# Curvature layer of a four-layer image kernel: four accumulating DMAs per chunk, and a new order of evictions, clips and derivatives

## The diff under test

- Three more sums of a chunk are formed by accumulating DMAs from GpSimd's queue: `uxx += uxy2` (before: a subtraction on VectorE), `ux += uy2` (before: a multiply-add), and `u += uxx`, the update (before: a multiply-add). The factors and signs that these operations held move into other operations: -2, -1, 0.01 and the coefficients in `scl`. The DMA that was there adds the other way round (`uy2 += ux2`).
- The edge columns of a chunk are copied in the next chunk, between its second and third product, once the update's DMA has landed.
- The five clips of the next chunk stand between the products instead of in one run, and K is computed before H.
- ScalarE evicts one derivative after each of five named functions, and the functions and the splits have a new order.
- The derivatives are formed in the order uxy, uy, ux, uyy, uxx (before: uyy, uxy, uy, ux, uxx).
- The first step of a channel stands outside the loop over the steps. A few memsets are added at the start.

```diff
-DVE_OPS = ["uxx_term", "uyy_term", "cross_term", "uxx_uyy", "det", "h_num", "h", "k", "clip_h", "clip_k",
-           "sum", "update", "edges"]
-ACT_OPS = ["uxy2", "uy2", "ux2", "den_k", "ln_h", "pow_h", "ln_k", "ln_h2", "inv_h", "inv_k"]
-COPIES_BY = [0, 0, 1, 1, 2, 2, 3, 4, 4, 5]
-SPLITS = {0: [(0, 2)], 1: [(0, 3)], 2: [(0, 4)], 3: [], 4: []}
-SPLITS_BEHIND = {2: [(1, 0)], 3: [(1, 1)]}
+DVE_OPS = ["uxx_term", "uyy_term", "uxx_uyy", "cross_term", "k", "clip_k", "h", "clip_h", "sum"]
+ACT_OPS = ["ux2", "uy2", "uxy2", "den_k", "ln_h", "ln_k", "pow_h", "inv_k", "ln_h2", "inv_h"]
+CLIPS = ["ux", "uxy", "uy", "uyy", "uxx"]
+EVICT_AFTER = {k: ["uy2", "uxy2", "ln_h", "pow_h", "ln_h2"] for k in range(3)}
+EVICT_AFTER[3] = ["ux2", "uy2", "uxy2", "den_k", "ln_k", "pow_h", "inv_h"]
+EVICT_AFTER[4] = ["ux2", "inv_k", "ln_h2"]
+HIGH_AFTER = {(0, "uy2"): 2, (0, "inv_h"): 3, (1, "den_k"): 3, (2, "pow_h"): 3, (4, "ux2"): 2}
+LOW_AFTER = {(0, "clips"): 2, (1, "clips"): 2, (1, "k"): 3, (2, "clips"): 3, (4, "uxx_term"): 2}
...
             if op == "uxy2":
-                act.wait_ge(dve_done, dve_at("det", g, c - 1))
+                act.wait_ge(det, added_at(g, c - 1))
             elif op == "uy2":
-                act.wait_ge(h_sum, sum_at(g, c - 1))
+                act.wait_ge(h_num, added_at(g, c - 1))
             elif op == "ux2":
-                act.wait_ge(dve_done, dve_at("h_num", g, c - 1))
+                act.wait_ge(h_sum, added_at(g, c - 1))
...
     @block.gpsimd
+        def chunk(g, c, k):
+            planes = slice(0, PLANES[k])
+            ux, uxx = (der[slot[k]][n][:, planes, :] for n in ("ux", "uxx"))
+            pool.wait_ge(dve_done, dve_at("uyy_term", g, c))
+            pool.sem_inc(terms_ready, 1)
+            pool.dma_start(uy2[:, planes, :], ux2[:, planes, :], accum_op=ALU.add).then_inc(h_sum, 16)
+            pool.wait_ge(dve_done, dve_at("uxx_uyy", g, c))
+            pool.wait_ge(act_done, act_at("uxy2", g, c))
+            pool.sem_inc(terms_ready, 1)
+            pool.dma_start(uxx, uxy2[:, planes, :], accum_op=ALU.add).then_inc(det, 16)
+            pool.wait_ge(dve_done, dve_at("cross_term", g, c))
+            pool.wait_ge(h_sum, added_at(g, c))
+            pool.sem_inc(terms_ready, 1)
+            pool.dma_start(ux, uy2[:, planes, :], accum_op=ALU.add).then_inc(h_num, 16)
+            pool.wait_ge(dve_done, dve_at("sum", g, c))
+            pool.sem_inc(terms_ready, 1)
+            pool.dma_start(inner(k), deriv(k, "uxx"), accum_op=ALU.add).then_inc(updated, 16)
...
     @block.vector
             dve.wait_ge(squared, split_at(g, c))
             dve.wait_ge(clipped, clip_at("uxx", g, c))
             nc.vector.scalar_tensor_tensor(out=y2, in0=y2, scalar=1.0, in1=uxx,
                                            op0=ALU.add, op1=ALU.mult).then_inc(dve_done, 1)
+            low("uxx_term")
             nc.vector.scalar_tensor_tensor(out=x2, in0=x2, scalar=1.0, in1=uyy,
                                            op0=ALU.add, op1=ALU.mult).then_inc(dve_done, 1)
-            dve.wait_ge(product, split_at(g, c))
-            nc.vector.scalar_tensor_tensor(out=ux, in0=ux, scalar=scl[:, 6:7], in1=uxy, ...)
-            nc.vector.tensor_tensor(uxx, uxx, uyy, ALU.mult).then_inc(dve_done, 1)
-            for ahead_by, k2 in SPLITS[k]: ... split_lo(g, s + ahead_by, k2)
-            dve.wait_ge(act_done, act_at("uxy2", g, c))
-            nc.vector.tensor_tensor(uxx, uxx, q, ALU.subtract).then_inc(dve_done, 1)
-            clips(g, s + (k + 1) // KINDS, (k + 1) % KINDS)
-            dve.wait_ge(h_sum, sum_at(g, c))
-            nc.vector.scalar_tensor_tensor(out=ux, in0=x2, scalar=scl[:, 1:2], in1=ux,
-                                           op0=ALU.mult, op1=ALU.add).then_inc(dve_done, 1)
-            dve.wait_ge(act_done, act_at("inv_h", g, c))
-            nc.vector.tensor_tensor(ux, ux, gg, ALU.mult).then_inc(dve_done, 1)
-            dve.wait_ge(act_done, act_at("inv_k", g, c))
-            nc.vector.scalar_tensor_tensor(out=uxx, in0=uxx, scalar=scl[:, 0:1], in1=uy, ...)
-            clip(ux, scl[:, 5:6], scl[:, 4:5]).then_inc(dve_done, 1)
-            clip(uxx, scl[:, 3:4], scl[:, 2:3]).then_inc(dve_done, 1)
-            for ahead_by, k2 in SPLITS_BEHIND.get(k, []): ... split_lo(g, s + ahead_by, k2)
-            gradient(g, c + 1, (k + 1) % KINDS)
-            add_and_clip(nc, uxx, uxx, ux, -1.0, 1.0).then_inc(dve_done, 1)
-            nc.vector.scalar_tensor_tensor(out=inner(k), in0=uxx, scalar=0.01, in1=inner(k),
-                                           op0=ALU.mult, op1=ALU.add).then_inc(dve_done, 1)
-            nc.vector.tensor_copy(u[k][:, :, 1:W + 1:W - 1], u[k][:, :, 2:W:W - 3]).then_inc(dve_done, 1)
+            if not first:
+                edges(g, c - 1, (k - 1) % KINDS)          # waits for updated
+            nc.vector.scalar_tensor_tensor(out=uxx, in0=uxx, scalar=-1.0, in1=uyy, ...)
+            clip_derivs(g, s1, k1, ["ux"])
+            dve.wait_ge(product, split_at(g, c))
+            nc.vector.scalar_tensor_tensor(out=ux, in0=ux, scalar=-2.0, in1=uxy, ...)
+            clip_derivs(g, s1, k1, ["uxy"])
+            low("clips")
+            clip_derivs(g, s1, k1, ["uy", "uyy"])
+            dve.wait_ge(det, added_at(g, c))
+            dve.wait_ge(act_done, act_at("inv_k", g, c))
+            nc.vector.scalar_tensor_tensor(out=uxx, in0=uxx, scalar=scl[:, 6:7], in1=uy, ...)
+            low("k")
+            clip(uxx, scl[:, 3:4], scl[:, 2:3]).then_inc(dve_done, 1)
+            clip_derivs(g, s1, k1, ["uxx"])
+            dve.wait_ge(h_num, added_at(g, c))
+            dve.wait_ge(act_done, act_at("inv_h", g, c))
+            nc.vector.scalar_tensor_tensor(out=ux, in0=ux, scalar=scl[:, 7:8], in1=gg, ...)
+            clip(ux, scl[:, 5:6], scl[:, 4:5]).then_inc(dve_done, 1)
+            add_and_clip(nc, uxx, uxx, ux, -0.01, 0.01).then_inc(dve_done, 1)
+            gradient(g, c + 1, k1)
```

More of the change, by code:

```diff
@@ L757 @@
     "ux": ("S", 8, {-1: -1, 1: 1}),
+    "uyy": ("DD", 64, {-2: 1, -1: 4, 0: 6, 1: 4, 2: 1}),
     "uxx": ("SS", 64, {-2: 1, 0: -2, 2: 1}),
@@ L833, in layer2 @@
     coef = sb("coef", [ROWS, 2])
-    scl = sb("scl", [ROWS, 7])
+    scl = sb("scl", [ROWS, 8])
     cst = sb("cst", [ROWS, 4])
@@ L837, in layer2 @@
     zeros = g2[:].rearrange("p a w -> p (a w)")[:, 0:C * B * WP // 128]
-    stage = [der[0]["ux"], der[0]["uy"]]
+    stage = [der[0]["uyy"], der[0]["uxy"]]
     coef_in, mats_in, coef_abs, setup = sem("coef_in"), sem("mats_in"), sem("coef_abs"), sem("setup")
@@ L849, in layer2 @@
     clipped, product, squared, mixed = sem("clipped"), sem("product"), sem("squared"), sem("mixed")
-    strip_sum, h_sum, h_terms = sem("strip_sum"), sem("h_sum"), sem("h_terms")
+    h_sum, h_num, det, updated = sem("h_sum"), sem("h_num"), sem("det"), sem("updated")
+    edged, sum_ready, terms_ready = sem("edged"), sem("sum_ready"), sem("terms_ready")
     D, A = len(DVE_OPS), len(ACT_OPS)
@@ L862, in clip_at, with edges_at, added_at @@
     def clip_at(name, g, c):
-        return g * (CHUNKS * NDER) + c * NDER + (NAMES.index(name) + 1)
+        return g * (CHUNKS * NDER) + c * NDER + (CLIPS.index(name) + 1)
     def act_at(op, g, c):
         return g * (CHUNKS * A) + c * A + (ACT_OPS.index(op) + 1)
-    def sum_at(g, c):
+    def edges_at(g, c):
+        return g * CHUNKS + c + KINDS + 1
+    def added_at(g, c):
         return g * (CHUNKS * 16) + (c * 16 + 16)
@@ L939, in _ @@
                          stencils[m].rearrange("p n q -> p (n q)")).then_inc(mats_in, 16)
-        sp.wait_ge(setup, 15)
+        sp.wait_ge(setup, 23)
         for r in (0, H + 1):
@@ L961, in exchange @@
                 return
-            sp.wait_ge(dve_done, dve_at("edges", g, s * KINDS + k))
+            sp.wait_ge(edged, edges_at(g, s * KINDS + k))
             if k == 0:
@@ L988, in channel @@
                 for k in ks:
-                    sp.wait_ge(dve_done, dve_at("update", g, (STEPS - 1) * KINDS + X_AT[k][1]))
+                    sp.wait_ge(edged, edges_at(g, (STEPS - 1) * KINDS + X_AT[k][1]))
                     load(x_buffer[k], k, g, x_in[k], inside)
@@ L1019, in _ @@
     def _(pe):
-        pe.wait_ge(setup, 15)
+        pe.wait_ge(setup, 23)
         pe.sem_inc(mm_done, EV)
@@ L1054, in copy_out @@
             c = s * KINDS + (k - since[k])
-            reader = {"uyy": "uxx_uyy", "uxy": "cross_term", "uy": "k", "ux": "sum", "uxx": "update"}[NAMES[o]]
-            act.wait_ge(dve_done, dve_at(reader, g, c))
+            if NAMES[o] == "uxx":
+                act.wait_ge(edged, edges_at(g, c))
+            else:
+                reader = {"uyy": "uxx_uyy", "uxy": "cross_term", "uy": "k", "ux": "sum"}[NAMES[o]]
+                act.wait_ge(dve_done, dve_at(reader, g, c))
             for k0, (name, user) in X_AT.items():
@@ L1090, in function @@
             elif op == "ln_k":
+                act.wait_ge(act_done, act_at("den_k", g, c))
```

(112 more changed lines are left out.)

## What the kernel has to compute

```python
def _derivs(u):                      # SOBEL_X, SOBEL_Y: 3x3 stencils over 8
    ux = _dwconv(u, SOBEL_X)
    uy = _dwconv(u, SOBEL_Y)
    uxx = _dwconv(ux, SOBEL_X)
    uxy = _dwconv(ux, SOBEL_Y)
    uyy = _dwconv(uy, SOBEL_Y)
    c = lambda t: jnp.clip(t, -10.0, 10.0)
    return (c(ux), c(uy), c(uxx), c(uxy), c(uyy))

def step(u, _):                      # alpha, beta: scalars; EPS = 1e-6; DT = 0.01
    ux, uy, uxx, uxy, uyy = _derivs(u)
    g2 = ux * ux + uy * uy
    denK = jnp.maximum(1.0 + g2, EPS)
    K = jnp.clip((uxx * uyy - uxy * uxy) / (denK * denK + EPS), -5.0, 5.0)
    denH = jnp.sqrt(1.0 + g2 + EPS)
    H = ((1.0 + uy * uy) * uxx - 2.0 * ux * uy * uxy + (1.0 + ux * ux) * uyy) / (2.0 * denH ** 3 + EPS)
    H = jnp.clip(H, -5.0, 5.0)
    diff = jnp.clip(alpha * K + beta * H, -1.0, 1.0)
    u = u + DT * diff
    u = jnp.pad(u[:, :, 1:-1, 1:-1], ((0, 0), (0, 0), (1, 1), (1, 1)), mode='edge')
    return (u, None)

u, _ = jax.lax.scan(step, x, None, length=10)
return 0.7 * u + 0.3 * x
```

## The kernel as it stood

| | before |
|---|---|
| time, median of 3 runs | 39653.4 us (39650.23 to 39660.36) |
| profiled execution: its time / its span | 39665.22 us / 39663.4 us |
| busy: TensorE matmul | 33469.8 us (84%) |
| busy: VectorE | 32298.3 us (81%) |
| busy: ScalarE | 26244.6 us (66%) |
| busy: GpSimd | 1257.0 us (3%) |
| mean granted TensorE clock | 0.931 of full speed |

### Its profile

How to read it: one execution, slowest core, us unless ns; L and a number is a source line. 1 busy time by engine, 2 the same in 40 slices (tenths; PEclk the granted TensorE clock), 3 DMA queues, 4 the chain that set the end, 5 groups by cost and what they waited for, 6 DMA issues and landing times. The chain is left out here.

```text
span 39663.4 us, 500010 instructions
## 1 busy us (share of the span) xinstructions
PE 33469.8 (84%) x184242; PEld 24918.3 (63%) x184242; DVE 32298.3 (81%) x24004; ACT 26244.6 (66%) x21895; POOL 1257.0 (3%) x1124
## 2 busy tenths in 40 slices
PE   8999999999878787877878787877878787787888
PEld 5565656566666666666666666666666666666666
DVE  6666666543899999999999999999999999999954
ACT  5555555552677777777777777777777777777752
POOL 0000000000000000000000000000000000000000
PEclk9999999999989899989989998988989998998999
DMA  1111111138311111111111111111111111111148
GB/s 20 20 20 20 20 20 20 20 91 249 82 36 30 39 27 39 27 39 32 34 39 28 39 27 39 27 39 39 27 39 27 39 27 38 39 27 39 28 148 255
DMA packets 513915, 1875.72 MB, mean 47 GB/s; under 512 B 61248, under 2 KB 211392, under 8 KB 336320
## 3 DMA queue, kind: packets, MB, share of 16 engines
q0 software_dynamic: 115200, 713.08, 9.0%
q1 hardware_dynamic: 359200, 877.37, 8.5%
q10 hardware_dynamic: 38272, 269.24, 2.4%
HBM read 719.58 MB, written 405.28 MB: 28 GB/s over the span
## 5 line engine op out<-in xcount | busy, mean ns | idle before, releaser
L1035 PE MATMUL l_ps<-l_hi,l_mats 128*128 128x510 f32 x46240 | 13427.0, 406 | 5531.2 <-ACT l_d_ux L1061 3156.9
L1035 PEld LDWEIGHTS l_ps<-l_hi,l_mats 128*128 128x128 f32 x46240 | 8908.7, 194 | 7941.5 <-ACT l_d_ux L1061 3218.5
L1035 PE MATMUL l_ps<-l_lo,l_mats 128*128 128x510 f32 x46240 | 13201.5, 401 | 0.0
L1035 PEld LDWEIGHTS l_ps<-l_lo,l_mats 128*128 128x128 f32 x46240 | 8926.7, 193 | 2083.2
L1083 ACT ACTIVATE l_d_uy<-l_g,l_cst 128x2040 f32<-128x2040 f32 (+1 forms) x800 | 1397.5, 1747 | 4282.7 <-DVE l_g L1188 4282.7
L500 DVE TENSOR_REDUCE l_top<-l_ps 128x8 f32<-128x512 f32 x2048 | 1409.3, 688 | 2709.1 <-PE l_ps L240 2708.2
L358 ACT ACTIVATE l_pt<-l_ps 128x512 f32<-128x512 f32 x2048 | 1220.8, 596 | 1832.9 <-PE l_ps L253 1829.8
L240 PE MATMUL l_ps<-l_kz,l_qz 128*64 128x256 f32 x16384 | 2203.1, 391 | 0.0
L269 PE MATMUL l_ps<-l_pt,l_vz 128*32 128x64 f32 x32768 | 2196.6, 220 | 0.0
L1180 DVE TENSOR_TENSOR l_lo<-l_u,l_hi 128x2056 fp32r<-128x2056 f32 (+1 forms) x800 | 1578.8, 1974 | 748.0 <-ACT l_hi L1051 747.9
L269 PEld LDWEIGHTS l_ps<-l_pt,l_vz 128*32 128x32 f32 x32768 | 1876.2, 110 | 332.7 <-issue 331.0
(11 more groups left out here) (165 smaller groups left out, 54563.8 us busy)
## 6 DMA issues: line engine op xcount, KB each, us to landing
l_ux<-l_uy POOLq DMA_DIRECT2D x640, 1024.0 KB, 6.9
l1a_in<-planes SPq DMA_DIRECT2D x85, 1028.0 KB, 4.8
l1b_in<-planes SPq DMA_DIRECT2D x85, 1028.0 KB, 10.7
l3a_in<-planes SPq DMA_DIRECT2D x85, 1028.0 KB, 4.8
l3b_in<-planes SPq DMA_DIRECT2D x85, 1028.0 KB, 10.9
l_xt<-x SPq DMA_DIRECT2D x512, 161.2 KB, 6.6
planes<-l_out SPq DMA_DIRECT2D x512, 128.5 KB, 3.8
l_u<-planes SPq DMA_DIRECT2D x64, 1028.0 KB, 9.4
```

Source lines behind the costliest of these rows:

```text
L1035: mm = nc.tensor.matmul(psum[:, banks(k, o).start + j, 0:NW], mats[:, int(k == STRIP_KIND), index[vert, f / div], :], part[b][:, j, 2 + x: ...
```

## Measured

Change in run time: -5.9%.

The changed kernel takes 37304.07 us (median, 37301.53 to 37319.29), the kernel before, run beside it, 39651.82 us (39646.79 to 39660.36): a ratio of 0.9409, 95% interval 0.9392 to 0.9425. That is 2348 us less, against 2853 us forecast; the time lies inside the stated range.

The account below looks back on a forecast made before the run. VectorE was taken to set the curvature layer's pace: 29.6 us of work removed a step, 17 us given back in waits, yet a step of 156 us instead of 174; 160 steps save 2.9 ms, giving 36,800 us (35,900 to 38,200).

Parts of the forecast that it names:

- 17 us a step to waits for transfers: Curvature layer: VectorE's waits for the four transfers a chunk give back 17 us a step, the large chunks' 4 us included.
- 5 us were set for the sum for K in the fourth chunk: Fourth chunk: the next chunk's clips are short, so the sum for K lands some 5 us late.
- 3 us for the fourth chunk's update: Before the small chunk's edge copy, the update's transfer is some 3 us late.
- 1 us for each large chunk: Large chunks: other products and clips cover most of the transfers, leaving 1 us of wait in each.
- 5 us for the small chunk's own transfers: Small chunk: its transfers are all latency, so VectorE waits some 5 us more.
- 174 us for one step: Curvature layer before the change: a 174 us stretch taken as one step of four large chunks and a small one.
- 18 us of gain by 160 steps: Curvature layer: a step becomes 18 us shorter, and 160 steps give 2.9 ms.
- the 156 us forecast: Curvature layer: a step takes about 156 us, which TensorE can hold with 142.64 us of matmuls.
- 29.6 us of work: VectorE loses three operations a chunk, 6.9 us in a large one and about 2 us in the small: 29.6 us a step.
- strongest way to a slower kernel: Overlapping transfers land twice as late: VectorE waits 36 us against 28 removed, about 40,950 us; chance of slower 0.09.

## Afterwards

### Why the prediction was right, and where it was not

**Main cause.** VectorE set the pace of the curvature layer, and the change took three of its operations in each chunk away. In an ordinary step (one time step, the ones at a channel's ends left out) its busy time fell from 160.8 to 133.1 us, 27.7 us, and waits for the transfers that do this work now, 16.3 us, gave part of it back. With the new order kept and the three additions back on VectorE, the kernel took 39141.11 us, so 1837 us of the 2348 us gained are the transfers' and 516 us (measured beside its own run of the kernel before) the order's. These shares hold for the order first and the transfers on top of it.

**The transfers earn only under cover.** With the same three transfers in the old order of clips, evictions and derivatives the kernel took 42718.36 us, 3067 us more than before: VectorE waited 49 us a step, for the numerator's sum and the update, to save 28. The order is therefore a small gain alone and the condition for the large one. How much of the 49 us comes from the clips' places was not taken apart: in that run the numerator's transfer was also issued behind the sum for K and landed in 11.2 us, which may have cost about 17 us a step (an estimate from the landings).

**The waits.** The prediction gave 17 us a step to waits for transfers, and the timeline of one step shows 17.3 us (16.3 us in the mean). The parts differ, and their agreement in sum is partly luck: 5 us were set for the sum for K in the fourth chunk and 7.30 us measured; 3 us for the fourth chunk's update, wanted inside the small chunk, and 3.85 us measured; 1 us for each large chunk, and 1.56 to 1.87 us measured in the other three; 5 us for the small chunk's own transfers, for which VectorE waits 0.05 us in the mean. The next chunk's clips, 1.22 us each, stand between its products and cover its short transfers (3.2 to 4.7 us to landing), and the first of them is under way during the wait for the fourth chunk's update.

**The base was mis-sized.** The prediction took 174 us for one step before and multiplied 18 us of gain by 160 steps. 174 us was the stretch's mean, 19000 us over 109 small chunks, and it held the channel's ends. An ordinary step took 169.5 us and takes 153.1 us now: 16.4 us gained, not 18, although the new step was 3 us shorter than the 156 us forecast. At a channel's end the two long intervals between small chunks were 179.9 + 207.5 us and are 178.7 + 193.1 us, 15.6 us less together and not 2 x 16.4. One reason is in the first of them: VectorE now waits 13.8 us there for a load of the input that is mixed in, and did not before. 16 channels x (8 x 16.4 + 15.6) = 2349 us, against 2348 us measured.

**A term was missing.** By its own terms the prediction had 29.6 us of work less 17 us of waits, 12.6 us a step, and still forecast 18. With the new order and VectorE doing the three sums itself a step took 165.6 us, so the transfers' part is 165.6 - 153.1 = 12.5 us, and that sum was right, by two small errors that cancel: the busy time fell by 27.7 us and not 29.6, and idle time grew by 15.2 us and not 17. The rest, 169.5 - 165.6 = 3.9 us a step, came from the order. VectorE was busy for 160.8 us with either order, and its idle time fell from 8.7 to 4.8 us: the wait for ScalarE's high split went from 502.6 us in 109 steps to 21.5 us in 111. Which part of the new order did it, the places of the splits, of the evictions or of the clips, no run separates. The prediction put 5.4 us of gain a step at this place without a term for it. By its own terms it would have given 12.6 us a step and some 37,640 us; the 37304 us measured lie between that and the 36,800 us it stated.

**One transfer earns nothing.** With the sum for K back on VectorE the kernel took 37157.24 us, 147 us less than the changed kernel. Its operation costs 9.4 us a step and its wait 11.5 us, yet the step stayed the same within 0.2 us: with the transfer gone, VectorE waits 3.3 us a step for ScalarE's reciprocal of K's denominator, which had stood hidden behind the wait for the transfer. So not all of that wait was the transfer's. Most of the 147 us comes from the channels' ends. There VectorE waits for a load of the input, which SyncE issues beside GpSimd's transfers, for 3.7 us instead of 13.8. With the update back the kernel took 38066.46 us (4.6 us more a step, against 9.4 us less a wait of 4.0 us), with the numerator's sum back 38648.12 us (9.2 us more, against 9.4 us less 0.8 us). To within 1 us these two match the operation's time less the wait: the numerator's, waited for least, earns most.

**Which side.** The forecast's strongest way to a slower kernel was that overlapping transfers land twice as late. They do get in each other's way, but less: the sum for K lands 10.0 us after its issue, against 6.9 us for the one transfer of the kernel before. With the same transfers in the old order the forecast's slower side did come about: the waits, 49 us a step, were more than the work taken away.

The Trainium skill, page "DMA: Bandwidth & Descriptors", section "Issuing engines are not separate DMA queues", says that DMAs started by ScalarE, SyncE or GpSimd end up on the same 16 engines and interleave there. The traces agree. Without the sum for K, GpSimd's transfer for the numerator landed in 7.4 us instead of 9.4 us, and a load of the input that SyncE issues in 11.5 us (second line) instead of 17.0 us (first):

```profile
l_d_uxx<-planes SPq DMA_DIRECT2D x22, 1024.0 KB, 17.0
...
l_d_uxx<-planes SPq DMA_DIRECT2D x24, 1024.0 KB, 11.5
```

### What to carry to other kernels

An operation moved from the busiest engine to an accumulating DMA is worth its duration less the wait for the landing, so look first for what other work stands between the transfer's inputs and its reader, chunk by chunk: the place where the neighbouring chunk is small is where cover runs out. Test such transfers one at a time, since one of several may earn nothing. A profile puts a wait down to what ended it last, so look also for what would have ended it next: taking the last one away gains only the difference. Take the length of a loop's pass from the distance of two equal instructions, not from a long stretch divided by a count, or the ends of the outer loop are counted as gain.

### What the hardware showed that was not expected

- Four accumulating transfers a chunk keep the DMA engines busy for 58.6% of the stretch on their queue, and a large one costs about as much of them as the single one before: 0.586 x 19000 / (4 x (478 + 119 / 4)) = 5.5 us, against 5.3 us (estimates that count a small transfer as a quarter of a large one). The longer landings fit waiting behind one another: the sum for K landed in 10.0 us where it was issued 2.4 us behind the first transfer, and in 7.3 us in the run with the old order, where it was issued about when the first had landed. Not all is explained by that: the first transfer takes 7.5 us, and 7.5 us too with the new order and no other accumulating transfer, against 6.9 us before.
- VectorE's and ScalarE's own operations did not slow down beside this traffic of 117 to 120 GB/s: VectorE's gradient products and the first product of a large chunk took 2277 to 2285 ns at 34 GB/s and 2277 to 2284 ns at 120 GB/s, ScalarE's first denominator function 2003 and 2001 ns.
- GpSimd's issue of the update took 1.21 us in the mean and that of the numerator's sum 1.15 us, against 0.86 us for the one issue of before. The update's is 1.3 us in each of the 640 large chunks and 0.86 us in each of the 160 small ones; what lengthens it was not isolated. The numerator's took under 1.0 us in 504 of 800 cases and over 1.4 us, 1.67 us in the mean, in 283. One of each kind, from GpSimd's timeline:

```profile
20032.09 0.86 POOL L1175 DMA_DIRECT2D l_d_ux<-l_uy  x1 [4.75 <-DMA l_uy<-l_ux]
...
20059.72 1.70 POOL L1175 DMA_DIRECT2D l_d_ux<-l_uy  x1 [0.87 <-DVE l_d_ux L1241]
```

  Of the 283 long ones 262 ran beside VectorE's clips for over 90% of their time, of the 504 short ones none. So issues beside a run of clips take some 0.8 us longer; no run moved the clips away to test it. The Trainium skill, page "SBUF — State Buffer", section "SBUF: two separate sides", says that GpSimd is locked out of a port pair that it shares with VectorE while VectorE runs certain operations, and cannot write descriptors. The traces fit this, but no run shows that the clips are such operations.
